# First layer of a graph network: five sum products spread over the last blocks of a one-hot gather on TensorE

**Profiler page.** The page is one execution under the profiler, slowest core; times in us unless marked ns, Lnnn a source line. Parts: engine busy times, 40 slices in busy tenths (PEclk is TensorE's granted clock), DMA queues, the critical chain, the costliest instruction groups (busy, mean ns, idle before and its releaser), DMA issues.

```text
span 8630.0 us, 156533 instructions
## 1 busy us (share of the span) xinstructions
PE 7382.7 (86%) x40552; PEld 4772.3 (55%) x40552; DVE 5630.5 (65%) x14128; ACT 2982.2 (35%) x12673; POOL 4879.3 (57%) x5214
## 2 busy tenths in 40 slices
PE   6888888888888888688888888888888888888888
PEld 5777777777777777544444444444444444444444
DVE  6666666666666666566666666666666666666666
ACT  2222222222222222244444444444444444444444
POOL 4666666666666666655555555555555555555554
PEclk9999999999999999788889899898888889998898
DMA  3111111111111111111111111111111111111111
GB/s 86 26 25 26 26 25 27 26 26 26 26 26 26 26 27 26 25 32 24 26 25 25 26 25 25 25 26 24 26 26 24 26 25 25 25 26 24 26 26 25
DMA packets 331940, 235.18 MB, mean 27 GB/s; under 512 B 109833, under 2 KB 328281, under 8 KB 331405
## 3 DMA queue, kind: packets, MB, share of 16 engines
q1 hardware_dynamic: 167500, 147.69, 6.3%
q0 software_dynamic: 163424, 84.00, 6.3%
q10 hardware_dynamic: 990, 3.21, 0.1%
HBM read 229.28 MB, written 5.23 MB: 27 GB/s over the span
## 4 chain that ended last, share of the span: by engine, by line
PE 33%; DVE 26%; issue 20%; another core or an unknown queue 17%; DVEq 5%; DMA 0%; ACT 0%; POOL 0%; SPq 0%; POOLq 0%; ACTq 0%
PE w_ps L701 21%; DVE prod L1182 5%; DVE prod L1174 5%; DVEq L997 3%; PE hp_ps L821 3%; PE sc_ps L795 2%; PE w_ps L711 2%; DVE t L1199 2%; DVE p L1167 2%; PE w_ps L780 2%; DVE reduced_sb L1143 1%; DVE z L1231 1%; DVE pick L1014 1%; DVE vsh L1160 1%
## 5 line engine op out<-in xcount | busy, mean ns | idle before, releaser
L457 POOL DMA_INDIRECT z<-h_table,idx x5107 | 4835.2, 947 | 3660.6 <-issue 1700.4
L701 PE MATMUL w_ps<-parts,pick 128*128 128x448 f32 x11662 | 2746.0, 388 | 324.8 <-issue 247.7
L701 PEld LDWEIGHTS w_ps<-parts,pick 128*128 128x128 f32 x11662 | 2276.7, 200 | 609.8 <-issue 396.9
L559 ACT ACTIVATE z<-z,squares 128x32 f32<-128x32 f32 x3125 | 796.1, 310 | 2712.9 <-issue 2087.6
L821 PE MATMUL hp_ps<-parts,pick 128*128 128x448 f32 x4340 | 1209.9, 410 | 319.4 <-issue 196.2
L610 ACT ACTIVATE hid<-w_ps,b_sb 128x320 f32<-128x320 f32 x625 | 329.8, 528 | 2777.2 <-remote 1810.5
L821 PEld LDWEIGHTS hp_ps<-parts,pick 128*128 128x128 f32 x4340 | 829.7, 203 | 730.9 <-issue 445.8
L1212 DVE TENSOR_TENSOR pick<-sc_ps,feat 128x896 fp32r<-128x896 f32 x310 | 338.4, 1092 | 1364.0 <-remote 1220.3
L795 PE MATMUL sc_ps<-prod,onehot 128*32 128x344 f32 x6250 | 982.5, 529 | 139.4 <-DVE reduced_sb L1144 138.2
L1014 DVE TENSOR_TENSOR pick<-sc_ps,feat 128x896 fp32r<-128x896 f32 x833 | 889.7, 1089 | 61.7 <-issue 58.8
L780 PE MATMUL w_ps<-w_sb,hid 64*128 64x256 f32 x5000 | 867.5, 453 | 43.6 <-issue 42.8
(11 more groups left out here) (92 smaller groups left out, 5253.5 us busy)
## 6 DMA issues: line engine op xcount, KB each, us to landing
z<-h_table,idx POOLq DMA_INDIRECT x5107
feat<-key_table SPq DMA_DIRECT2D x311, 192.0 KB
ft_sh_sb<-in_ft_sh SPq DMA_DIRECT2D x313, 180.0 KB
feat<-key_table SPq DMA_DIRECT2D x210, 64.0 KB
h_table<-big SPq DMA_DIRECT2D x10, 280.0 KB
rel_sb<-in_dst_t SPq DMA_DIRECT2D x1, 1562.5 KB
idx_all<-in_src_t SPq DMA_DIRECT2D x1, 1532.5 KB
squares<-in_ew_t SPq DMA_DIRECT2D x1, 1532.5 KB, 11.8
```

What stands on the lines that cost most here:

```text
L457: pool.indirect_dma_start(z[:, r, u, :], None, rows, bass.IndirectOffsetOnAxis(ap=idx[:, r, u:u + 1], axis=0)).then_inc(z_in[r], 16)
L559: last = nc.scalar.activation(z[:, r, u, :], z[:, r, u, :], ACT.Copy, scale=ew_all[:, bass.ds(n * G + u, 1)])
L701: mm = pe.matmul(fold_ps[:, pick_banks[k], 0:NC * D], pick[:, k, blk, :], parts[:, t, :, blk, :], start=(blk == 0 and t == 0), stop=(blk = ...
```

**Timings so far.**

| what | number |
|---|---|
| median of 3 runs | 8630.71 us (8624.22 to 8639.04) |
| profiled execution, time | 8631.85 us |
| its span | 8630.0 us |
| mean granted TensorE clock | 0.902 |
| PE busy | 7382.7 us (86%) |
| PE weight loads busy | 4772.3 us (55%) |
| DVE busy | 5630.5 us (65%) |
| POOL busy | 4879.3 us (57%) |
| ACT busy | 2982.2 us (35%) |
| share of the span's last chain | PE 33%, DVE 26%, issue 20% |

**Task.**

```python
edge_index = jnp.stack([src, dst])
h = jnp.maximum(_layernorm(x, axis=-1), 0.0)
msgs = h[src] * edge_weight[:, None]                       # a row of 32 per edge, times one weight
x = x + jax.ops.segment_sum(msgs, dst, num_segments=12500) # added up by destination
h = jnp.maximum(_layernorm(x, axis=-1), 0.0)
x = x + _L1_gnn_ref(h, edge_index, ...)                    # second layer, an MLP gives each edge's weights
return x
```

**Modification.** The helper `tile_sums(u)` does one of the five sum products of supertile n - 4. With the old order all five stood behind the last pick of step n. Now the one with u = 0 stands behind block 2 of the step's last pick, u = 1 behind block 3, and so on; u = 4 stands behind block 6, the last. The two waits that guard the sums move with u = 0, and the signal `picked` is still given by the last block's product, now ahead of u = 4. The number of products, their operands and their banks stay. In the last four steps, which have no pick, the five stay together.

```diff
+                v = (r - 4) % R0
+                sums_due = s is None or s >= 4
+
+                def tile_sums(u):
+                    if u == 0:
+                        pe.wait_ge(msg0_ready, n - 3)
+                        if s is None or s >= 7:
+                            pe.wait_ge(acc0_done, n - 6)
+                    mm = pe.matmul(total0_ps[v % PEG], z[:, v, u, :], onehot[:, v, u, :],
+                                   start=(u == 0), stop=(u == G - 1))
+                    if u == G - 1:
+                        mm.then_inc(sum0_ready, 1)
+
                 if s is None or s < S:
                     for e in range(picks_of(r)):
                         i, k = first_pick(b, r) + e, (first_pick(0, r) + e) % SLOTS
@@ -700,17 +713,13 @@
                             for t in range(2):
                                 mm = pe.matmul(fold_ps[:, pick_banks[k], 0:NC * D], pick[:, k, blk, :], parts[:, t, :, blk, :],
                                                start=(blk == 0 and t == 0), stop=(blk == GB - 1 and t == 1))
-                        mm.then_inc(picked, 1)
-
-                if s is None or s >= 4:
-                    v = (r - 4) % R0
-                    pe.wait_ge(msg0_ready, n - 3)
-                    if s is None or s >= 7:
-                        pe.wait_ge(acc0_done, n - 6)
+                            if blk == GB - 1:
+                                mm.then_inc(picked, 1)
+                            if sums_due and e == picks_of(r) - 1 and blk >= GB - G:
+                                tile_sums(blk - (GB - G))
+                elif sums_due:
                     for u in range(G):
-                        mm = pe.matmul(total0_ps[v % PEG], z[:, v, u, :], onehot[:, v, u, :],
-                                       start=(u == 0), stop=(u == G - 1))
-                    mm.then_inc(sum0_ready, 1)
+                        tile_sums(u)
             supertiles(pe, R0, sum0, lag=4)
```

**Outcome.** The edit hardly moved the run time (+0.47%).

The changed kernel takes 8670.53 us (median of 8 runs, 8663.5 to 8681.33) against 8630.55 us before (8 runs, 8624.22 to 8639.04): ratio 1.0047, 95% interval 1.0036 to 1.0058. That is 40 us slower. The direction was forecast; the forecast of 8970 us (8720 to 9150) was far too high.

What follows compares the result with a forecast made beforehand. The prediction took TensorE to bound the first layer. Four more crossings at 0.20 us give 500 us, or 250 at half price; it took 0.55 us per supertile, 340 us, on top of 8630.55: 8970 us, range 8720 to 9150.

Steps and rivals of the forecast that it cites:

- TensorE sets the pace, so its gain or loss comes through nearly whole: First layer: 625 supertiles take 3508 us, 5.61 each; PE, busy 2982 us, was said to pass on nearly any change.
- The others have over 1 us of slack: First layer, per supertile: engines besides PE, with DVE busy 2220 us and POOL 2147, were said to have over 1 us spare.
- A turn to the sums and back costs 0.20 us on top of the sums: PE between wide gather products and small sums: each crossing costs about 0.20 us; four more add 0.80 per supertile, 500 us.
- Some of it, about a third, will be missing, since the first load of a sum without a wait of its own can run ahead: Sums placed between wide products: early loads trim the added 0.80 us to about 0.55 per supertile, 340 us in all.
- The strongest way to the other side: the price is that of the waits, the loads of single sums hide under wide products, 8510 us: PE's single sums: saves up to 0.2 us per supertile, kernel about 8510 us; faster by over 0.2% given 0.12.
- my price of 0.55: First layer, PE: about 0.55 us added per supertile for four more crossings to the sums, 340 us in all.

**Why the prediction was right in direction and wrong in size.**

**The main cause of the outcome.** The change makes TensorE's work in the first layer about 780 us longer, and 740 of these fall into time in which TensorE had not been working at full pace. At full clock and without stops, TensorE's work for a supertile of before takes 4.42 us: 18.67 wide products at 0.203 us each, and 0.63 us for the one block of five small sum products. The kernel before took 5.66 us per supertile, and this pace was set not by TensorE's work but by a lack tied to GpSimd's indirect gathers. After the change TensorE needs 5.68 us (the same wide products and five turns to a single sum and back, 0.38 us each) and has just overtaken that pace; only the excess shows. The number: with GpSimd cut to one gather per supertile (the other rows left as old data) the kernel took 7856.8 us with the sums in one block and 8636.0 us with the sums in five turns, 779 us apart; with all gathers the two are 40 us apart.

**"TensorE sets the pace, so its gain or loss comes through nearly whole": wrong, the step that failed.** It was read from a busy share of 85% against 61% for GpSimd, and from a chain of TensorE's products and issue gaps. Two signs spoke against it. The first was 16.8% of "issue" in that chain: stops of up to 2.4 us, many in the middle of a pick (the wide products that gather one tile), where the program has no wait. I counted them as part of TensorE's own time, which would stay and be added to. The second was the granted clock of 0.93. In the rows it falls to 0.50 after such stops, never without one, and it stood at 1.00 throughout the first layer with one gather per supertile, when the stops were gone. Hence the products at the slow clock were a result of the stops too. This agrees with the Trainium skill, TensorE: Matmul & The Clock Gate, section "What's actually happening", by which the slow clock is the default and activity releases it. A stretch with stops and a low clock is not full, whatever its busy share says. With only half the columns in each wide product the kernel took 8613.4 us, 17 us less than before, which no engine that sets a pace would show.

**"The others have over 1 us of slack": wrong for GpSimd.** Its gathers start every 1.25 us when they follow each other, 4.58 us for the 3.67 of a supertile, and the remaining 1.07 us were no slack. With three gathers per supertile it waited 1.08 us, and the pace fell to 4.83 us. It waits there for a signal that comes late: in the kernel before its first gather behind a pause starts 4.8 us (median) after the end of the sum that it waited for, and 0.75 us with one gather per supertile. By the Trainium skill, DMA: Bandwidth & Descriptors, section "SWDGE vs HWDGE vs iDMA", a GpSimd core computes the descriptors of such transfers in software; here GpSimd is busy for 0.947 us per gather of 128 rows.

**"A turn to the sums and back costs 0.20 us on top of the sums": right in kind, too small.** The pace rose by 1.26 us for four more turns (4.417 to 5.677 us with the gathers cut), 0.315 us each. The prediction subtracted 0.43 us for the ten records of a block's sums, 0.043 each; most of them follow each other in 0.032 us, so 0.11 us of the 0.43 belong to the way in and out as well, and 0.20 becomes 0.31. Around a lone sum the first record comes 0.297 us after the wide product ahead of it, where two wide products are 0.203 us apart, its two records lie 0.053 us apart, the next wide product comes 0.126 us later, and the one behind that 0.308 us later. The price sits on both sides of the sum.

**"Some of it, about a third, will be missing, since the first load of a sum without a wait of its own can run ahead": wrong.** The four sums without a wait of their own enter as slowly (0.297 us) as one block with its waits did (0.290 to 0.297). The price is not that of a semaphore. Whether the difference of data type (float32 between float32r) or of columns (32 between 128) makes it was not tried.

**"The strongest way to the other side: the price is that of the waits, the loads of single sums hide under wide products, 8510 us": did not happen.** Nothing was hidden.

**The size, and luck.** My two errors ran against each other: the price was 1.26 us per supertile, not 0.55, and of it 0.06 us arrived (5.66 to 5.71). An order with three turns, which needs 5.05 us of TensorE per supertile (4.42 + 2 x 0.315) and so stays below the old pace, took 8645.6 us, 1.0018 of before. Had my price of 0.55 been right, TensorE would have needed 4.42 + 0.55 = 4.97 us and stayed below it too. So a slowdown clear of 0.2% came partly by luck: the true price was just large enough to pass 5.66.

**What stays open.** How the gathers hold TensorE up. It is not by a wait for data: the weighted rows were ready 12 to 14 us ahead of their sums (medians of the kernel after and before). In the stops products of TensorE start about 0.7, 1.4 or 2.1 us after the one before (252 of 424, in the kernel before), and the sequencers of VectorE, ScalarE and SyncE have records of 0.7 us at times; signals of finished sums are recorded up to several us after the product's end. With one gather per supertile all 625 signals came within 0.1 us, and VectorE's and ScalarE's slow records were gone. In the kernel before, TensorE's stops end about 1.6 us after GpSimd begins a pause, and GpSimd pauses for those late signals. That fits a loop in which TensorE recovers only while GpSimd stands still, but the loop is read from times alone and was not tested. That the gathers cause the stops is shown; the path (descriptors, the transfers themselves, or the fetching of instructions beside them) is not. The profile's two queues of instruction transfers moved 26 packets in the whole run, so a repeated fetching over them isn't seen. Eight more instructions of TensorE per supertile cost only about 27 us, so a fixed rate of TensorE's instructions is ruled out.

**What to carry to other kernels.**

Before pricing a change by the busiest engine, work out what that engine needs per turn at full clock and without stops; if this is well below the measured turn, look for the engine or queue whose own period, gaps included, matches it. Here extra work on the busy engine was nearly free up to that period (15 us for the order with three turns) and cost its whole price once the other was relieved, and a saving on it was worth little (17 us for half of the columns). An idle share of the other engine is no proof of slack: ask whether what it waits for is really late or only its signal. On TensorE, keep small float32 products in one block: each lone one between wide float32r products cost 0.38 us of its time, against 0.63 us for all five together.

**What the runs showed of the hardware that was not expected.**

- TensorE stopped inside a run of products with no wait in the program, for up to 2.4 us between single instructions in the rows shown, in a kernel whose GpSimd issues indirect gathers most of the time (3.67 per 5.66 us, 1.25 us each). With one gather per supertile it did not.
- Signals of finished sums came late in that kernel: GpSimd's first gather behind a pause started 4.8 us (median) after the end of the sum that it waited for, against 0.75 us with one gather per supertile.
- Each interval at the half clock came after such stops, though not each stop brought one: 92 intervals and 508 us in the first layer of before, 4 and 31 us after the change, none with one gather per supertile.
- Going from a 128x448 float32r product to a 32-column float32 one and back cost 0.38 us for the pair of records, though most records within a block lie 0.032 us apart.
